# Routing fourteen strips instead of twelve by sorting, with rows placed strip by strip and results scattered straight to the output

### What is the reference?

```python
# x is (8192, 128), adj (8192, 8192), 32 experts with hidden size 32, all float32
x = x + relu(d[:, None] * adj * d[None, :] @ layernorm(x) @ W)      # d = adj.sum(1) ** -0.5
y = layernorm(x)
idx = argmax(y @ router_w.T + router_b)                             # one expert for each row
h = relu(y @ W1[idx] + b1[idx])
x = x + relu(h @ W2[idx] + b2[idx])
```

### What was edited?

`NR` becomes 14, so no masked strip is left in the middle of phase 2 and two stay at the end. `place` is gone: `rank` finds the places of its own strip, opening new 128-row tiles for an expert as its rows come; `f_ranked` is raised after a longer list of VectorE operations. A new step `mark` counts on TensorE which expert owns each tile. A row goes out with its unnormed copy and its number (257 words), strip by strip, into `sorted_rows`, which is filled with zeros and a row number out of range during phase 1. A finished tile is maxed with zero, added to its unnormed rows and scattered to `out` by row number. There are 22 groups for 20, one to a step for two. The `adds` and the gather at the end are gone.

```diff
-    NR = 12
+    NR = 14
...
-        step(at + 7, "rank", n)
-    step(at + 7, "place")
-    PLACED = at + 7
+        step(at + 7, "rank", n)
+        step(at + 9, "mark", n)
+    PLACED = at + 9
...
-        step(min(end - 1, FIRST_GROUP + k // 2), "group", k)
+        step(min(end - 1, FIRST_GROUP + k), "group", k)
...
 # GpSimd, phase 1
+            FILL_FROM, FILL = 11, 5
             for s in range(STRIPS):
                 load_x(s, s)
+                if s >= FILL_FROM:
+                    for k in range(FILL * (s - FILL_FROM), min(GROUPS, FILL * (s - FILL_FROM + 1))):
+                        pool.dma_start(sorted_v[k], no_row[:, :].unsqueeze(1).broadcast_to((P, TG, WIDE)))\
+                            .then_inc(zeroed, 16)
...
 # GpSimd, phase 2
+            for n in range(NR):
...
+                pool.wait_ge(f_placed, n + 1)
+                for b in range(B):
+                    j = B * n + b
+                    pool.indirect_dma_start(out=sorted_rows,
+                                            out_offset=bass.IndirectOffsetOnAxis(ap=pos[:, j:j + 1], axis=0),
+                                            in_=row_of(n)[:, b, :], in_offset=None)\
+                        .then_inc(rows_sorted[n % ROW_RING], 16)
...
             for k in range(GROUPS):
                 pool.wait_ge(r_res, k + 1)
-                pool.dma_start(z_rows_v[k], res[k % RES_RING].rearrange("p (k f) -> p k f", k=TG))\
-                    .then_inc(res_out[k % RES_RING], 16)
+                for j in range(TG):
+                    pool.indirect_dma_start(out=out, in_offset=None, in_=res[k % RES_RING][:, D * j:D * j + D],
+                                            out_offset=bass.IndirectOffsetOnAxis(
+                                                ap=out_row[:, TG * k + j:TG * k + j + 1], axis=0),
+                                            bounds_check=N - 1, oob_is_err=False).then_inc(res_out[k % RES_RING], 16)
...
 # ScalarE, group
-                if k + TILE_RING < GROUPS:
-                    act.wait_ge(r_turned, k + 1)
-                    act.dma_start(y_tile[k % TILE_RING].rearrange("p (k f) -> p k f", k=TG), y_rows_v[k + TILE_RING])\
-                        .then_inc(tile_in[k % TILE_RING], 16)
+                if TILE_RING <= k + 2 < GROUPS:
+                    act.wait_ge(r_res, k + 2 - TILE_RING + 1)
+                    act.dma_start(tile[(k + 2) % TILE_RING], sorted_v[k + 2]).then_inc(tile_in[(k + 2) % TILE_RING], 16)
...
 # VectorE
             def rank(n):
...
                 dve.wait_ge(f_rank_made, n + 1)
-                chain(nc.vector.tensor_tensor(ranks, pm[:, 0:B * E].rearrange("p (b e) -> p b e", b=B),
-                                              run.unsqueeze(1).broadcast_to((P, B, E)), ALU.add))
-                chain(nc.vector.tensor_tensor(run, run, pm[:, B * E:B * E + E], ALU.add))
-                chain(nc.vector.tensor_tensor(ranks, ranks, onehot_all[:, n, :, :], ALU.mult))
-                nc.vector.tensor_reduce(rank_all[:, B * n:B * n + B], ranks, AX.X, ALU.add).then_inc(f_ranked, 1)
...
+                if n > 0:
+                    dve.wait_ge(f_tiles_counted, n)
+                chain(nc.vector.tensor_tensor(now, before, pm[:, B * E:B * E + E], ALU.add))
+                chain(nc.vector.tensor_tensor(over, now, held, ALU.subtract))
+                chain(nc.vector.tensor_tensor(wants, over.unsqueeze(2).broadcast_to((P, E, TG)),
+                                              steps.unsqueeze(1).broadcast_to((P, E, TG)), ALU.is_gt))
+                chain(nc.vector.tensor_reduce(more, wants, AX.X, ALU.add))
+                chain(nc.vector.tensor_tensor_scan(upto[n % 2], one, more, 0.0 if n == 0 else upto[(n + 1) % 2][:, E - 1:E],
+                                                   ALU.mult, ALU.add))
+                chain(nc.vector.tensor_tensor(base, upto[n % 2], more, ALU.subtract))
+                chain(nc.vector.tensor_tensor(gap, held, before, ALU.subtract))
+                chain(nc.vector.scalar_tensor_tensor(jump, base, float(P), behind, ALU.mult, ALU.subtract))
+                chain(nc.vector.tensor_tensor(start, behind, gap, ALU.subtract))
+                chain(nc.vector.tensor_tensor(late, in_strip, wide(gap), ALU.is_ge))
+                chain(nc.vector.tensor_tensor(late, late, wide(jump), ALU.mult))
+                ins = nc.vector.tensor_tensor(ranks, in_strip, wide(start), ALU.add)
+                ins.then_inc(f_ranked, 1)
...
+                nc.vector.tensor_copy(pos[:, B * n:B * n + B], rank_row).then_inc(f_placed, 1)
...
 # TensorE
+            def mark(n):
+
+                pe.wait_ge(f_marked, n + 1)
+                for b in range(B):
+                    ins = nc.tensor.matmul(rz[0:1, 0:GROUPS * TG], expert_no[:, b:b + 1], opens_tile[:, b, :],
+                                           start=(n == 0 and b == 0), stop=(n == NR - 1 and b == B - 1))
+                ins.then_inc(f_tiles_counted, 1)
```

More of the change, by code:

```diff
@@ L44, in gnn_ffn_kernel @@
     PACKED = HID + D + 1
+    WIDE = 2 * D + 1
+    NOWHERE = 1 << 20
     def kept(s, t):
@@ L141, in gnn_ffn_kernel @@
         step(at + 7, "rank", n)
-    step(at + 7, "place")
-    PLACED = at + 7
-    at += 15
+        step(at + 9, "mark", n)
+    PLACED = at + 9
+    FIRST_GROUP = PLACED + 9
     for n in range(NR, STRIPS - 2):
-        at = max(ready[n], at)
+        at = max(ready[n], PLACED + 1)
         step(at, "message", n)
@@ L153, in gnn_ffn_kernel @@
         step(at + 9, "emit", n)
-        at += 9
-    FIRST_GROUP = at + 1
+        FIRST_GROUP = max(FIRST_GROUP, at + 10)
     for k in range(GROUPS + 2):
-        step(min(end - 1, FIRST_GROUP + k // 2), "group", k)
+        step(min(end - 1, FIRST_GROUP + k), "group", k)
     m, n = STRIPS - 2, STRIPS - 1
-    at = max(ready[m], FIRST_GROUP + GROUPS // 2 + 1)
+    at = max(ready[m], FIRST_GROUP) + 1
     assert at + 7 < end
@@ L167, in gnn_ffn_kernel @@
         ("route", n), ("experts", m, 3), ("choose", n), ("emit", m)])
-    adds = {0: range(0, 4), 1: range(4, 7), 3: range(7, 9)}
     for c in range(QUARTERS):
-        steps_at[end] += [("experts", n, c)] + [("add", k) for k in adds.get(c, ())]
-    steps_at[end] += [("emit", n)] + [("add", k) for k in range(9, NR)]
+        steps_at[end] += [("experts", n, c)]
+    steps_at[end] += [("emit", n)]
     TAIL = end + 1
@@ L175, in gnn_ffn_kernel @@
     out_v = out.rearrange("(s p b) f -> s p b f", s=STRIPS, b=B)
-    y_rows = nc.dram_tensor("y_rows", (GROUPS * TG * P, D), F32, kind="Internal").ap()
-    z_rows = nc.dram_tensor("z_rows", (GROUPS * TG * P, D), F32, kind="Internal").ap()
-    y_rows_v, z_rows_v = (v.rearrange("(g k p) f -> g p k f", k=TG, p=P) for v in (y_rows, z_rows))
+    sorted_rows = nc.dram_tensor("sorted_rows", (GROUPS * TG * P, WIDE), F32, kind="Internal").ap()
+    sorted_v = sorted_rows.rearrange("(g k p) f -> g p k f", k=TG, p=P)
     ctx = ExitStack()
@@ L211, in gnn_ffn_kernel @@
         discard = sb("discard", [P, 2, CW], BF16)
+        no_row = sb("no_row", [P, WIDE])
         def spare(k, at, size):
@@ L222, in x1_of @@
         def x1_of(n):
-            return prod[:, ffn[n], :].rearrange("p (b d) -> p b d", b=B) if n < NR else x1[:, n % 2, :, :]
+            return row_of(n)[:, :, D:2 * D] if n < NR else x1[:, n % 2, :, :]
         y = spare(6, 0, B * D).rearrange("p (b d) -> p b d", b=B)
         def y_of(n):
-            return y_all[n].rearrange("p (b d) -> p b d", b=B) if n < NR else y
+            return row_of(n)[:, :, 0:D] if n < NR else y
         hot_t = [spare(5, k * B * P // 2, B * P // 2).bitcast(BF16)[0:3 * E, :] for k in range(2)]
@@ L266, in room, with row_of @@
             return raw_flat[:, cut[0] - size:cut[0]]
-        y_all = [room(B * D) for _ in range(NR)]
+        ROW_RING = 3
+        row = [room(B * WIDE).rearrange("p (b f) -> p b f", b=B) for _ in range(ROW_RING)]
+        def row_of(n):
+            return row[n % ROW_RING]
         hid_r = [room(TG * P) for _ in range(2)]
@@ L271, in gnn_ffn_kernel @@
         WEIGHTS = RING * TG
-        weights_at = cut[0]
         weights = [room(PACKED + 3)[:, 0:PACKED] for _ in range(WEIGHTS)]
-        TILE_RING, RES_RING = 4, 4
-        y_tile, res, y_tile_t = y_all[0:TILE_RING], y_all[TILE_RING:TILE_RING + RES_RING], y_all[8:10]
-        scratch = raw_flat[:, weights_at:cut[0]]
+        RES_RING = 7
+        res = [room(TG * D) for _ in range(RES_RING)]
+        TILE_RING = 5
+        prod_flat = prod[:, STRIPS - 11:STRIPS, :].rearrange("p s r -> p (s r)")
+        tile = [prod_flat[:, TG * WIDE * k:TG * WIDE * k + TG * WIDE].rearrange("p (k f) -> p k f", k=TG)
+                for k in range(TILE_RING)]
         cut2 = [SLOTS2 * HB * ROWS]
@@ L287, in gnn_ffn_kernel @@
         y_t = [room2(B * P), spare(4, 0, B * P)]
-        onehot_all = room2(BLOCKS * E // 2).bitcast(BF16).rearrange("p (n b e) -> p n b e", n=NR, b=B)
+        y_tile_t = [room2(TG * P) for _ in range(2)]
```

(177 more changed lines are left out.)

### Where does the old version spend its time?

How to read it: one execution, slowest core, us unless ns; L and a number is a source line. 1 busy time by engine, 2 the same in 40 slices (tenths; PEclk the granted TensorE clock), 3 DMA queues, 4 the chain that set the end, 5 groups by cost and what they waited for, 6 DMA issues and landing times.

```text
span 1230.2 us, 14916 instructions
## 1 busy us (share of the span) xinstructions
PE 1101.8 (90%) x4918; PEld 834.0 (68%) x4918; DVE 712.2 (58%) x1164; ACT 687.9 (56%) x2220; POOL 159.2 (13%) x206
## 2 busy tenths in 40 slices
PE   0336588999999999999999999999999979999996
PEld 0225476888888888888888888755555535567555
DVE  4676767786778686675867665153344373333325
ACT  6788888898978786787877676111011102223222
POOL 1000000000000000000000000222100047512475
PEclk9966878999999999999999999999999999999999
DMA  9999999999999898787978776499888849669924
GB/s 378 427 430 428 426 413 417 388 422 376 407 409 347 329 372 324 312 316 293 347 289 314 263 306 231 152 380 342 311 274 276 269 138 345 224 203 294 314 91 155
DMA packets 74094, 391.52 MB, mean 318 GB/s; under 512 B 9288, under 2 KB 29984, under 8 KB 57632
## 3 DMA queue, kind: packets, MB, share of 16 engines
q1 hardware_dynamic: 55680, 358.94, 76.2%
q0 software_dynamic: 9536, 27.32, 6.5%
q10 hardware_dynamic: 8800, 4.30, 1.2%
HBM read 372.70 MB, written 17.83 MB: 317 GB/s over the span
## 4 chain that ended last, share of the span: by engine, by line
PE 71%; DMA 12%; ACT 11%; DVE 4%; issue 2%; SPq 1%; DVEq 0%; ACTq 0%
PE bank L873 37%; PE bank L888 20%; DMA raw<-in_adj 12%; ACT discard L560 9%; PE bank L1027 2%; PE bank L1011 2%; PE bank L900 2%; PE bank L996 2%; PE bank L985 2%; PE bank L926 1%; PE bank L940 1%; PE bank L975 1%; DVE prod L680 1%; PE bank L934 1%; DMA turned<-in_adj_t 1%
## 5 line engine op out<-in xcount | busy, mean ns | idle before, releaser
L560 ACT ACTIVATE discard<-raw 128x512 bf16<-128x512 f32 x920 | 564.6, 616 | 32.7 <-DMA raw<-in_adj 31.9
L873 PE MATMUL bank<-turned,g 128*128 128x256 f32 x2120 | 490.6, 388 | 9.8 <-DVE turned L680 9.4
L873 PEld LDWEIGHTS bank<-turned,g 128*128 128x128 f32 x2120 | 409.9, 195 | 68.5 <-DVE turned L680 11.0
L680 DVE STREAM_TRANSPOSE turned<-raw 128x1024 f32<-128x1024 f32 x265 | 308.1, 1211 | 40.3 <-DMA raw<-in_adj 36.0
L888 PE MATMUL bank<-turned,g 128*128 128x512 f32 x608 | 279.6, 603 | 8.0 <-DMA turned<-in_adj_t 7.3
L888 PEld LDWEIGHTS bank<-turned,g 128*128 128x128 f32 x608 | 110.4, 192 | 122.0 <-issue 111.8
L560 ACT ACTIVATION_READ_ACCUMULATOR discard<-raw 128x1 f32 x920 | 172.6, 188 | 0.0
L449 POOL DMA_DIRECT2D xs<-in_x x32 | 17.6, 551 | 863.5 <-DVE g L688 706.2
L873 PE MATMUL bank<-prod,g 128*128 128x256 f32 x464 | 112.4, 386 | 2.5 <-DVE prod L680 2.5
L873 PEld LDWEIGHTS bank<-prod,g 128*128 128x128 f32 x464 | 89.1, 193 | 16.3 <-DVE prod L680 4.1
L900 PE MATMUL bank<-part,quads 128*128 128x8 f32 x256 | 37.4, 273 | 68.7 <-ACT discard L560 68.6
(11 more groups left out here) (121 smaller groups left out, 705.1 us busy)
## 6 DMA issues: line engine op xcount, KB each, us to landing
raw<-in_adj SPq DMA_DIRECT2D x128, 2048.0 KB, 9.8
turned<-in_adj_t SPq DMA_DIRECT2D x152, 512.0 KB, 5.1
xs<-in_x POOLq DMA_DIRECT2D x32, 256.0 KB, 5.7
raw<-in_pack SPq DMA_DIRECT2D x80, 80.5 KB, 3.1
y_rows<-raw POOLq DMA_DIRECT2D x20, 256.0 KB, 7.1
z_rows<-raw POOLq DMA_DIRECT2D x20, 256.0 KB, 4.6
raw<-y_rows ACTq DMA_DIRECT2D x16, 256.0 KB, 3.9
out<-prod SPq DMA_DIRECT2D x12, 256.0 KB, 3.0
```

The costliest lines, as they stand in the source:

```text
L560: nc.scalar.activation(discard[:, k % 2, :], raw[:, n % RAW, i, :], ACT.Copy, accum_out=part[:, s % 2, u, i, q:q + 1])\
L680: nc.vector.transpose(dst, src[:, :, :, p[2] % TQ, :]).then_inc(piece_turned, 1)
L873: ins = nc.tensor.matmul(bank[:, HROWS * u:HROWS * u + HROWS], g[:, t, b, :], slot(p)[:, b, :], start=(b == groups[0] and i in opens), sto ...
```

### How long did it take before?

| | |
|---|---|
| time, median of 3 runs | 1233.41 us (1231.63 to 1233.94) |
| profiled execution, its own time | 1232.0 us |
| its span | 1230.2 us |
| PE busy | 1101.8 us (90%) |
| DVE busy | 712.2 us (58%) |
| ACT busy | 687.9 us (56%) |
| POOL busy | 159.2 us (13%) |
| chain that ended last | PE 71%, DMA 12%, ACT 11%, DVE 4% |

### What was expected?

The prediction took TensorE to bound phase 2 and added up its time: -30 + 5 + 2 - 8 - 2 + 21 = -12 us, giving 1222 us, with 1206 to 1240 us as the range.

### Faster or slower?

New time over old: 1.0037, so close to no change.

The kernel got slightly slower: 1238.56 us (median of 7 runs, 1237.11 to 1239.52) against 1233.76 us before (7 runs), a ratio of 1.0037 with a 95% interval of 1.0024 to 1.0051. That lies inside the stated range, 1206 to 1240 us, close to its upper end, and on the other side of the kernel before than was forecast. The profiled execution has a span of 1236.8 us.

The account below looks back on a forecast made before the run.

Parts of the forecast that it names:

- Two masked strips gone, two groups more: Phase 2 on TensorE: removing two masked strips of 15.0 us each saves 30 us; two added groups cost 5.2 us.
- Twelve stalls of 1.75 us: TensorE before `message` waits for `f_ranked`, now after twelve chained VectorE operations (3.2 us): about 1.75 us per strip, 21 us.
- Fourteen steps that count tiles: Fourteen `mark` steps on TensorE, a few short matmuls each, put at 2 us in all.
- The wait for placing all rows at once: Between 990 and 1080 us, TensorE's wait for `place` and the weight loads queued behind it goes, saving about 8 us.
- The end: The end of the kernel loses its adds, saving about 2 us.
- The fills in phase 1: Filling `sorted_rows`, over 11 MB of writes beside the reads of `adj`, costs only a microsecond or two.
- a last stage bound by its transfers: Groups turn DMA-bound, steps stretch from 4.5 to 5.5 us, 22 us over all, about 1246 us; slower overall had chance 0.18.

### Why was the prediction wrong?

The forecast was 1222 us, a gain of 12; the kernel took 1238.56 us against 1233.76, 4.8 us more. The main cause of that outcome is the wait that placing strip by strip put on TensorE: the next strip's first matmuls cannot write the PSUM bank until VectorE has read the sums out of it, and that reading now stands at the end of twelve chained operations. With the sums copied out first, the step that counts tiles one piece later, and the operations that carry the sums on moved behind the next strip's first step (`message`), the kernel took 1215.34 us, 23.2 us less and 1.4% below the kernel before the change. The forecast had this wait in its sum, and nearly at its price, so the wait makes the kernel slower but does not explain the miss.

The step of the forecast that failed is another one: its sum let the groups start without a pause and gave the last stage no waiting at all. The late request for the first tiles cost 7.7 us and the later tiles 3.5 us, and the step that counts tiles, put at 2 us, took 6.3 us and waited 3.0 us more. Term by term:

- **Two masked strips gone, two groups more: -30 + 5 us.** The mechanism was right, and in the kernel before the second masked strip ran for 15.0 us like the first. With twelve strips routed in the new manner the kernel took 1253.57 us, so routing two more is worth 15.0 us, known to about 3 us, after all that they cost, their placing and a wait at the first group among it.
- **Twelve stalls of 1.75 us, 21 us.** Right in mechanism and close in size. The twelve VectorE operations lasted 3.27 us from the first to the last, and TensorE idled 19.9 us over twelve strips. With the wait taken away the distance from one strip's first matmuls to the next strip's fell from 18.61 to 16.75 us, so a stall cost 1.86 us with the restart behind it, and twelve cost 22.3 us, 1.3 more. The nearness is in part luck: the figures given for it, 3.2 us less a piece of 1.81 us, make 1.4 us a stall and 17 us in all, and no reason was given for 1.75.
- **Fourteen steps that count tiles, 2 us.** Mis-sized. Without any wait the distance was still 16.75 us against 16.30 before, so a counting step takes 0.45 us and fourteen take 6.3 us, 4.3 more: its matmuls last 0.25 us, and the multiplications that it splits last 7.07 us instead of 6.87.
- **The wait for placing all rows at once, -8 us.** Right in mechanism: before, TensorE idled 7.3 us for pieces whose loads stood in SyncE's queue behind the weight loads; after, no such wait is left. The eight multiplications behind it took 5.99 us where 3.60 is usual, so it had cost 9.7 us, 1.7 more than the term.
- **The first group: the missing term.** SyncE asked for the first tile only at 1083.54 us and TensorE idled 6.2 us, then ran its next piece in 3.41 us instead of 1.91, 7.7 us together. With the tiles asked for four pieces earlier they came in time and the kernel took 1230.84 us, 7.7 us less. The forecast did not set the moment of that request against the moment at which TensorE is through with its pieces; before, a masked strip of 15.0 us had stood between the two, and the change took it out.
- **Smaller waits, also missing.** Later tiles 3.5 us (9.7 less 6.2), the counting steps of the last two strips 3.0 us, the first matmuls of the fourteenth strip for its sums 0.8 us.
- **The end, -2 us.** It saved more. From the first matmul of the last expert stage (1186.98 us before, 1198.99 after) to the end of the span it took 43.2 us before and 37.8 after, 5.4 us less: three adds and their stores no longer come behind the last masked strip.
- **The fills in phase 1, a microsecond or two.** No run had the fills alone. The first strip's first matmuls came at 793.25 us before and between 792.88 and 796.18 us in the five profiled kernels with the fills, so the price was small and is not told apart from the spread.

From -12 the corrections +1.3, +4.3, -1.7, +7.7, +3.5, +3.0, +0.8 and -3.4 lead to +3.5 us. Most were read from single executions, whose spans differ by 6.6 us where the medians differ by 4.8; the one to three microseconds that remain are not assigned to a cause.

The forecast's strongest way to a slower kernel was a last stage bound by its transfers, some 22 us. The kernel did end slower, but not so: with TensorE over 20 us earlier at the groups, the waits for tiles were 8.3 us instead of 9.7, and with the first request moved they fell to 2.1. Most of what that stage lost to waiting, 6.2 of 9.7 us, was the late first request. No run has both the early copy and the earlier request.

The Trainium skill, in "VectorE: DVE Perf Modes", section "The TRN2 errata — SBUF-src ops pay a fixed extra latency per instruction", says that VectorE operations that read SBUF pay a fixed time each, so that many small ones pay it many times. The trace agrees: an operation on 128 x 32 elements takes 0.19 us and one on 128 x 128 takes 0.29, and the two 128 x 128 operations that read the sums from PSUM take 0.29 as well. A quarter of the columns saves only 0.10 us, so twelve small operations last over 3 us although they touch little data.

### What carries over to other kernels?

When a change lengthens a chain on an engine with time to spare, ask which semaphore another engine waits for, and at which operation of the chain it is raised; here one early copy out of the shared bank brought 8.5 us, and 23.2 us once the next reader of the chain and the operations that carry its sums on were moved as well. Price a stall, or a small step put into a loop, by the period of the loop before and after: a stall of 1.63 us lengthened it by 1.86 us, and a step whose matmuls last 0.25 us by 0.45 us. Where work is taken out ahead of a stage, set the request that feeds the stage against the moment at which the stage can now start; here it came 1.1 us ahead of it where it had come 13.2 us ahead.

### What did the runs show of the hardware?

- After 6.2 us without work TensorE came back at a granted clock of 0.50, the 1.2 GHz level, between 1090.9 and 1095.3 us, and a piece took 3.41 us instead of 1.91; the same happened in the kernel before, where after 6.72 us without work the clock stood at 0.50 from 1012 to 1016 us. The twelve waits of at most 2.0 us left the granted clock at 1.00 (793 to 1085 us). With the first tiles asked for earlier the clock stayed at 1.00 from 1084 to 1090 us. The Trainium skill, in "TensorE: Matmul & The Clock Gate", section "Part 1: The HAM clock gate", says that the throttled state is the default and that activity releases it; the trace agrees.
- A stop too short to lower the clock cost a little more than its length: behind a wait of 1.63 us the eight matmuls of `message` added 1.13 us to the chain instead of 0.89.
- GpSimd issued one scatter of 128 rows every 1.29 us (0.98 us busy and 0.30 idle), from 1103 us on with hardly a longer pause. The 88 scatters so took longer than the groups, and ran on behind them into the last expert stage, where no wait of TensorE in the trace ends with one of them.
